# Attention inside a four-stage block on one core: maxima six units ahead of the exponentials, and a shift that is turned mid-step and carried in two parts

## The diff under test

The lead goes from eight units to six. The transpose of the next item's maxima moves from the start of step 5 to the middle of step 5, behind its first two exponentials; for the first item it moves from before unit 18 to before unit 17. ScalarE now writes the rounded copy first and the full copy second. The two DMAs of the rounded part wait for it alone, and those of the remainder for GpSimd's subtraction. VectorE's normalization of an earlier output is moved so that it meets the same step.

```diff
--- before.py
+++ after.py
@@ -63,8 +63,9 @@
 MBANKS = ((4, 5), (6, 7))
 HT = QH * TC
 NU = NI * HT
-LEAD = 8
-TURN_MAX_AT = 2
+LEAD = 6
+TURN_FIRST_AT = HT + 1
+TURN_MAX_STEP, TURN_MAX_AFTER = BT - LEAD // 2, 2
 TURN_O_AT = 2
 COPY_O_AFTER = 2
 HEADS = (2, 3, 0, 1)
@@ -86,17 +87,17 @@
     e, m = itertools.count(), itertools.count()
     exps, turned_max, units, turned_o = {}, {}, {}, {}
     for u in range(HT + LEAD):
-        if u == HT + TURN_MAX_AT:
+        if u == TURN_FIRST_AT:
             turned_max[0] = next(e)
         units[u] = next(m)
     for hn in range(NI):
         for s in range(BT):
             u = HT * (hn + 1) + LEAD + 2 * s
-            if u % HT == TURN_MAX_AT and hn + 1 < NI:
-                turned_max[hn + 1] = next(e)
             if s == TURN_O_AT and hn % 2 == 0 and hn:
                 turned_o[hn // 2 - 1] = next(m)
-            for j in heads(hn, s):
+            for at, j in enumerate(heads(hn, s)):
+                if (s, at) == (TURN_MAX_STEP, TURN_MAX_AFTER) and hn + 1 < NI:
+                    turned_max[hn + 1] = next(e)
                 exps[hn, s, j] = next(e)
             if u < NU:
                 units[u], units[u + 1] = next(m), next(m)
@@ -298,7 +299,7 @@
         e_mm, e_read, pv_mm = sem("e_mm"), sem("e_read"), sem("pv_mm")
         o_copied = sem("o_copied")
 
-        m_mm, m_read, nm_ready, shift_split = sem("m_mm"), sem("m_read"), sem("nm_ready"), sem("shift_split")
+        m_mm, m_read, shift_high, shift_split = sem("m_mm"), sem("m_read"), sem("shift_high"), sem("shift_split")
         attn_flat = sem("attn_flat")
         ao_biased, stored = sem("ao_biased"), sem("stored")
 
@@ -380,10 +381,10 @@
 
             def load_shift(hn):
 
-                sp.wait_ge(shift_split, hn + 1)
                 n, half = divmod(hn, 2)
-                for a in range(2):
-                    for i in range(PARTS):
+                for i, split in enumerate((shift_high, shift_split)):
+                    sp.wait_ge(split, hn + 1)
+                    for a in range(2):
                         at = a * HALF + SHIFT_ROW + i
                         dst = qt[n % NBUF][at:at + 1, half, :, :].bitcast(F32)
                         sp.dma_start(dst.rearrange("a j (k p) -> a (j k) p", p=P),
@@ -489,7 +490,8 @@
 
             def split_shift(hn):
 
-                pool.wait_ge(nm_ready, hn + 1)
+                pool.wait_ge(shift_high, hn + 1)
+                pool.wait_ge(e_read, E_TURN_MAX[hn] + 1)
                 pool.tensor_tensor(nm_s[:, 1, :], nm[:, :], nm_s[:, 0, :], ALU.subtract).then_inc(shift_split, 1)
 
             quad_v(0)
@@ -679,10 +681,8 @@
                 if hn:
                     act.wait_ge(shift_in, hn * SHIFT)
                 src = bank(e_bank(E_TURN_MAX[hn]))[0:HT, 0:P]
-                act.activation(nm[:, :], src, ACT.Copy, scale=-1.0)
-                act.activation(nm_s[:, 0, :].bitcast(F32R), src, ACT.Copy, scale=-1.0).then_inc(e_read, 1)
-                act.wait_ge(e_read, E_TURN_MAX[hn] + 1)
-                act.sem_inc(nm_ready, 1)
+                act.activation(nm_s[:, 0, :].bitcast(F32R), src, ACT.Copy, scale=-1.0).then_inc(shift_high, 1)
+                act.activation(nm[:, :], src, ACT.Copy, scale=-1.0).then_inc(e_read, 1)
 
             def copy_o(n):
                 act.wait_ge(pv_mm, (n + 1) * 2 * BT)
@@ -697,11 +697,11 @@
                 n, half = divmod(hn, 2)
                 for s in range(BT):
                     step = hn * BT + s
-                    if (LEAD + 2 * s) % HT == TURN_MAX_AT and hn + 1 < NI:
-                        negate(hn + 1)
                     if step >= NPB:
                         act.wait_ge(pv_mm, step - NPB + 1)
                     for at, j in enumerate(heads(hn, s)):
+                        if (s, at) == (TURN_MAX_STEP, TURN_MAX_AFTER) and hn + 1 < NI:
+                            negate(hn + 1)
                         slot = E_EXP[hn, s, j]
                         act.wait_ge(e_mm, slot + 1)
                         act.activation(pexp[step % NPB][:, j, :], bank(e_bank(slot)), ACT.Exp,
@@ -1004,7 +1004,7 @@
 
             for u in range(NU):
                 n, at = divmod(u, 2 * HT)
-                if at == 2 * HT - TURN_O_AT * 2 and n:
+                if at == HT + LEAD + 2 * TURN_O_AT and n:
                     norm_o(n - 1)
                 unit_max(u)
             dve.wait_ge(m_read, M_TURN_O[NQ - 2] + 1)
@@ -1375,19 +1375,21 @@
                 pe.wait_ge(shift_in, (hn + 1) * SHIFT)
                 for s in range(BT):
                     step, u = hn * BT + s, HT * (hn + 1) + LEAD + 2 * s
-                    if u % HT == TURN_MAX_AT and hn + 1 < NI:
-                        turn_max(hn + 1)
                     if s == TURN_O_AT and half == 0 and n:
                         turn_o(n - 1)
                     if hn == NI - 1 and s in PROJECT_AT:
                         pe.wait_ge(m_read, M_UNIT[NU - 1] + 1)
                         project(PROJECT_AT.index(s))
                     if not has_units(hn, s):
-                        for j in LATE_HEADS:
+                        for at, j in enumerate(LATE_HEADS):
+                            if (s, at) == (TURN_MAX_STEP, TURN_MAX_AFTER) and hn + 1 < NI:
+                                turn_max(hn + 1)
                             exp_mm(hn, s, j)
                         pv(step - 1, 0, CH)
                         continue
                     for part in range(2):
+                        if (s, 2 * part) == (TURN_MAX_STEP, TURN_MAX_AFTER) and hn + 1 < NI:
+                            turn_max(hn + 1)
                         max_unit(u + part)
                         max_mm(u + part, 0)
                         exp_mm(hn, s, HEADS[2 * part])
```

## What the kernel has to compute

```python
def _L0_attn_b_ref(x, qkv_w, qkv_b, out_w, out_b):
    qkv = x @ qkv_w.T + qkv_b
    qkv = jnp.transpose(qkv.reshape(B, S, H, 3 * hd), (2, 0, 3, 1))
    q, k, v = jnp.split(qkv, 3, axis=2)
    scores = jnp.einsum('hbds,hbdt->hbst', q, k) / jnp.sqrt(jnp.float32(hd))
    w = jax.nn.softmax(scores, axis=-1)
    attn = jnp.einsum('hbst,hbdt->hbsd', w, v)
    attn = jnp.transpose(attn, (1, 3, 0, 2)).reshape(B, S, E)
    return attn @ out_w.T + out_b

x = x + _L0_attn_a_ref(_layernorm(x), ...)
x = x + _L0_ffn_ref(_layernorm(x), ...)
x = x + _L0_attn_b_ref(_layernorm(x), ...)
x = x + _L0_ffn_ref(_layernorm(x), ...)
```

## Baseline

| | before |
|---|---|
| median of 3 runs | 535.56 us (534.84 to 535.74) |
| the profiled execution's own time | 534.02 us |
| its span in the trace | 532.0 us |
| TensorE (PE) matmuls busy | 499.4 us, 94% |
| VectorE (DVE) busy | 443.0 us, 83% |
| ScalarE (ACT) busy | 352.0 us, 66% |
| first score matmul of the attention, last product with the values | 132.1 us, 490.5 us |

### Profiler output for the unedited kernel

How to read it: one execution, slowest core, us unless ns; L and a number is a source line. 1 busy time by engine, 2 the same in 40 slices (tenths; PEclk the granted TensorE clock), 3 DMA queues, 4 the chain that set the end, 5 groups by cost and what they waited for, 6 DMA issues and landing times.

```text
span 532.0 us, 10257 instructions
## 1 busy us (share of the span) xinstructions
PE 499.4 (94%) x4110; PEld 228.9 (43%) x4110; DVE 443.0 (83%) x666; ACT 352.0 (66%) x679; POOL 69.7 (13%) x89
## 2 busy tenths in 40 slices
PE   3999998997899999999999999999999999998797
PEld 2454565774333333333333333333333333333476
DVE  5699249877997999999999999999999999912853
ACT  2736213343005888988888888888888888898431
POOL 4399930000010001001001000000000000000000
PEclk9999999999556999999999999999999999999999
DMA  8100000045300112002001101100200000000001
GB/s 213 36 2 2 1 9 1 1 174 196 106 1 1 42 42 75 9 1 61 24 1 47 38 2 35 48 2 22 62 2 2 2 2 3 1 1 2 0 21 60
DMA packets 14109, 17.96 MB, mean 34 GB/s; under 512 B 3599, under 2 KB 10174, under 8 KB 13550
## 3 DMA queue, kind: packets, MB, share of 16 engines
q1 hardware_dynamic: 13036, 16.58, 10.5%
q0 software_dynamic: 240, 0.46, 0.4%
q10 hardware_dynamic: 786, 0.27, 0.2%
HBM read 11.70 MB, written 5.24 MB: 32 GB/s over the span
## 4 chain that ended last, share of the span: by engine, by line
PE 82%; DVE 10%; ACT 4%; issue 1%; DMA 1%; SPq 0%; ACTq 0%
PE ps L1298 30%; PE ps L1349 26%; PE ps L1073 7%; PE ps L1083 6%; DVE mx L977 4%; PE ps L1316 2%; PE ps L1094 2%; DVE h L761 2%; PE ps L1119 1%; ACT gate L707 1%; PE ps L1105 1%; PE ps L1130 1%; DVE x L869 1%; PE ps L1060 1%; DVE st L738 1%
## 5 line engine op out<-in xcount | busy, mean ns | idle before, releaser
L977 DVE TENSOR_REDUCE mx<-ps 128x1 f32<-128x1024 f32 x256 | 311.7, 1224 | 14.8 <-PE ps L1298 11.6
L1298 PE MATMUL ps<-kt,qt 62*128 62x512 f32 x512 | 197.2, 469 | 6.3 <-DVE mx L977 4.7
L1316 PE MATMUL ps<-qt,kt 64*128 64x512 f32 x512 | 182.5, 450 | 1.4 <-ACT gate L707 1.3
L707 ACT ACTIVATE acc<-ps 128x512 f32<-128x512 f32 x256 | 138.3, 603 | 24.7 <-PE ps L1316 19.7
L707 ACT ACTIVATE gate<-ps 128x512 f32<-128x512 f32 x256 | 138.0, 603 | 15.2 <-PE ps L1316 9.9
L1298 PEld LDWEIGHTS ps<-kt,qt 62*128 62x128 f32 x512 | 81.4, 196 | 111.4 <-DVE mx L977 81.9
L1349 PE MATMUL ps<-gate,val 128*32 128x256 f32 (+1 forms) x976 | 81.2, 405 | 3.8 <-ACT gate L707 3.8
L1316 PEld LDWEIGHTS ps<-qt,kt 64*128 64x128 f32 x512 | 75.7, 186 | 12.7 <-ACT gate L707 5.4
L1349 PE MATMUL ps<-acc,val 128*32 128x256 f32 (+1 forms) x968 | 80.3, 403 | 0.9 <-ACT acc L707 0.9
L493 POOL TENSOR_TENSOR nm_s<-nm,nm_s 16x128 f32<-16x128 f32 x16 | 7.1, 447 | 266.8 <-ACTq L685 266.8
L1349 PEld LDWEIGHTS ps<-gate,val 128*32 128x32 f32 x976 | 19.3, 108 | 46.8 <-issue 24.8
(11 more groups left out here) (179 smaller groups left out, 362.2 us busy)
## 6 DMA issues: line engine op xcount, KB each, us to landing
qt<-q_scr SPq DMA_DIRECT2D x64, 64.0 KB
kt<-k_scr SPq DMA_DIRECT2D x32, 128.0 KB
x<-in_L_attn_a_x SPq DMA_DIRECT2D x4, 256.0 KB, 5.3
q_scr<-attn SPq DMA_DIRECT2D x4, 256.0 KB, 2.2
k_scr<-attn SPq DMA_DIRECT2D x4, 256.0 KB, 2.6
q_scr<-gate SPq DMA_DIRECT2D x4, 256.0 KB, 2.3
k_scr<-gate SPq DMA_DIRECT2D x4, 256.0 KB, 2.6
qt<-nm_s SPq DMA_DIRECT2D x64, 4.0 KB
```

The source lines that it names most:

```text
L707: act.activation(pexp[step % NPB][:, j, :], bank(e_bank(slot)), ACT.Exp, scale=SCALE).then_inc(e_read, 1)
L977: dve.tensor_reduce(mx[:, item % 2, at:at + 1], pair(lo), AX.X, ALU.max).then_inc(m_read, 1)
L1298: mm = pe.matmul(bank(m_banks(M_UNIT[u])[keys]), qt[r][rows, half, jj, c * P:(c + 1) * P], kt[r][rows, jj, keys, :], start=True, stop=True)
L1316: pe.matmul(bank(e_bank(slot)), kt[r][rows, jj, s // TC, s % TC * P:(s % TC + 1) * P], qt[r][rows, half, jj, :], start=True, stop=True).th ...
```

## On the chip

About level: a run takes 0.33% less time than it did.

| | before | after |
|---|---|---|
| median, first comparison (20 runs each) | 535.72 us | 533.71 us |
| ratio to before, 95% interval | | 0.9967 [0.9956, 0.9977] |
| the profiled execution's own time | 534.02 us | 533.46 us |
| its span in the trace | 532.0 us | 531.4 us |

A forecast was written before the change was run, and what follows sets the result against it. The prediction took VectorE's reductions to set the pace of the lead, and VectorE to be busy without a gap in the body. It summed 535.56 - 2.03 + 0.3 = 533.8 us, with a range of 532.5 to 535.3 us.

The forecast's parts named there:

- Two units leave the lead: In the lead, where only maximum units run at VectorE's pace, exponentials start two units earlier, taking 2.53 us off the path.
- One step without units takes two: In the body, one step that had no units now has two and goes from 1.96 to 2.46 us, adding 0.50 us.
- The order of the copies and DMAs is off the path: The order of the shift's two copies and DMAs costs nothing if it lands in time; two and a half steps, 6.2 us.
- The wait of some tenths: At the last item, whose remaining steps are short, perhaps some tenths of a us waiting for the shift; none in the body.
- The mid-step turn costs 0.02 us for each of 15: Moving TensorE's transpose of an item's maxima to mid-step was allowed 0.02 us for each of 15 turns, 0.3 us in all.
- the prediction's strongest counter-case: Each mid-step turn delays the product with the values, or the shift lands late, by 0.2 us: 3.0 us, giving 536.5 us.
- ScalarE's two copies ahead of the step's last exponentials: Mid-step, the copies take about 0.42 us before the last two exponentials; ScalarE has only 0.20 us free in a step.

## Looking back

### Why the prediction was right

The prediction was 533.8 us, and the median is 533.71 us. A turn, in what follows, is TensorE's transpose of an item's maxima, and the shift is what is made of it and carried to the query operand. The main cause is as forecast: with six maximum units instead of eight ahead of the exponentials, the stretch in which nothing but maxima runs lasts 27.49 instead of 30.01 us. With the lead alone put back to eight, and all else of the change kept, the kernel took 536.32 us, 1.0022 of the kernel before, where the change stands at 0.9967. Point by point:

- *Two units leave the lead, -2.53 us.* Measured -2.52 us in the pair of traces. Over all traces it is 27.3 to 27.6 us with six units and 29.8 to 30.0 us with eight.
- *One step without units takes two, +0.50 us.* Against the kernel with the lead alone put back to eight, the steps with units took 2.56 us more, and those behind them 1.95 us less: +0.61 us. A second trace of the changed kernel gives +0.50 us.
- *The order of the copies and DMAs is off the path.* Right. The carrying in two parts alone, on the kernel before, took 535.08 us (0.9999 of before). With the old carrying put back in the changed kernel the steps with and without units stayed within 0.07 us, and no item waited, though the first DMA came 0.7 us later; it took 534.28 us. The sooner carrying gives room instead of time: at the last item the shift landed 4.76 us after its turn with it and 5.94 us without it, and the item's first score matmul came 6.01 us after the turn in both. The wait of some tenths that the prediction allowed for there didn't come.
- *The mid-step turn costs 0.02 us for each of 15, 0.3 us in all.* This is the term that was mis-sized. It is about 0.07 us for each turn in the body, a third of the 0.2 us of the prediction's strongest counter-case. In all it is 1.07 us by the traces of two kernels that both have a lead of eight and the carrying in two parts, and differ by the place of the turn; their times were 536.32 and 535.08 us. With the turn put at the start of a step, the turns in the changed kernel stood 41.27 instead of 41.40 us apart over two items, so it is the place that costs.
- The reason that the prediction gave for it, ScalarE's two copies ahead of the step's last exponentials, doesn't fit the rows. What is late is TensorE's second score matmul behind the turn. The turn takes one of the three banks that go round, so this matmul has to wait for the exponential that ScalarE is just working on. That exponential ends 0.46 us after the turn begins (216.93 + 1.09 - 217.56) where the turn stands mid-step, and 0.40 us after (217.66 + 1.09 - 218.35) where it stands at the start of a step; the weight load behind it moves with it, by 0.06 to 0.07 us. This is read from the rows; a fourth bank wasn't tried.

So the order of the work is worth -0.98 us by the traces (the lead -2.52, the steps with units +3.32 with one step more and the turns, those behind them -1.78), not the -1.73 us forecast; a second trace of the changed kernel gives -1.28 us. That the number came out within 0.1 us is in part luck. In the profiled pair, 0.44 us come from TensorE's clock, which rose from half to full 6.3 us after the first score matmul of the exponentials, where before it took 7.3 us. The second trace of the same kernel, at 7.3 us, had only 0.04 us of it, and its second comparison gave 0.9985, 0.8 us by the ratio. About 1.3 us, between the two comparisons, fits the traces best (-1.42 and 357.06 - 358.38 = -1.32 us over the attention); the first median's 2.0 us lies above it. No run shows that the clock's part belongs to the change: with a lead of four units, the shortest, the clock rose last, after 8.4 us.

### What to carry to other kernels

A lead before a software pipeline costs its whole length at the slower engine's pace, and giving back part of it is worth that length less what the pipeline's last, idle steps now have to take in (here 2.5 us less 0.6, and less 1.1 for the turn that had to move with it). It can be cut until the value that the lead protects lands late: here that value needs 4.4 to 4.5 us, and with four units, at one and a half steps of 3.7 us, every item waited and the kernel took 541.31 us. An extra tenant of a small ring of buffers costs least where the ring's reader is furthest along with the buffer that is needed next (here at the start of a step, by 0.06 to 0.07 us each time), but only if the slack behind that place still covers the slowest transfer, not the usual one: with the turn a half step later the gain of 0.85 us went into two waits of 0.64 and 0.48 us.

### What the runs showed of the hardware

- A shift's landing has a tail. By the trace's record of their semaphore, the four DMAs of a shift landed 4.4 to 4.6 us after the turn for nearly every item with the carrying in two parts, and some 5.1 us after it with the old carrying. But one shift of 16 came at 5.80 us with the turn at the start of step 6 (TensorE went on at 5.84 us), one at 6.05 us in the second trace of the change, where the next item began at 6.43 us and didn't wait, and one at 5.77 us in the kernel before. In the stretch of the first, 444.0 to 450.2 us, SyncE issued no other DMA, and the DMA engines were 2% busy. In each of the three, one packet of the shift begins 0.3 to 0.8 us behind the others, within 0.02 us of the end of an 8 or 16 KB packet of an instruction queue (448.93 against 448.94 us, 222.79 against 222.81, 367.01 against 367.01). That fits a packet that had to wait for the other on its DMA engine, which isn't shown: beside many other shifts such packets ran without any delay. A fourth late one, 5.32 us with the carrying in two parts alone, had its last issue held up, 1.48 instead of 0.63 us, and no packet behind. An estimate from these numbers: with the old carrying a landing 1.6 us late comes at 6.7 us, and the next item of a lead of six would wait.
- TensorE's granted clock fell from full (2.4 GHz) to half (1.2 GHz) 3.2 us into the lead before the change, in which TensorE had been busy for 1.53 us, and stayed there to the lead's end, with 26.58 of the whole lead's 30.00 us recorded as busy. It rose again 6.3 to 8.4 us after the first score matmul of the exponentials in the eight traces, and 6.3 and 7.3 us after it in two traces of the same kernel. That alone moves the attention by up to 0.4 us from run to run of one kernel, as much as the smaller terms of this change.
